# One transformer layer with 16 experts: blocks of sorted token-expert pairs in place of every expert over every token

### Which function is being tuned?

```python
x = layernorm(x + attention(x))
logits = x @ router_weight.T + router_bias
top_val, top_idx = top_k(logits, 4)
scores = zeros_like(logits).at[arange(T)[:, None], top_idx].set(softmax(top_val))
gate_up = einsum('th,ehd->etd', x, gate_up_proj) + gate_up_bias[:, None, :]
gate = minimum(gate_up[..., ::2], 7.0)
up = clip(gate_up[..., 1::2], -7.0, 7.0)
out = einsum('etd,edh->eth', (up + 1) * gate * sigmoid(1.702 * gate), down_proj) + down_bias[:, None, :]
x = layernorm(x + (out * scores.T[:, :, None]).sum(axis=0))
```

### What does the change do?

Each chosen pair of a token and an expert becomes a row of a list. While attention runs, and after it, each tile's four choices get a place in their expert's part of a table in HBM (by a matmul with a triangular matrix of ones), and GpSimd writes token number and weight there with four indirect DMAs for a tile. A count of each expert's rows, rounded up to blocks of 128, gives a table of 48 blocks: the expert and the first row of each. The expert part then goes through a fixed 47 blocks of 128 rows. For each, SyncE loads the slots and the down weights of the block's expert, GpSimd gathers 128 rows of z from HBM by an indirect DMA, TensorE transposes and multiplies them in plain fp32, and GpSimd adds the 128 output rows to one of two arrays in HBM by an indirect DMA that accumulates. Empty slots gather and add rows behind the 1024 tokens. All up weights (8 MB) are loaded during attention and stay in SBUF; TensorE picks an expert's by an address that it reads from the table. The biases are added on TensorE. In the end both arrays are loaded, added and normalised. The loop over the attention tiles is unrolled.

```diff
+BLOCKS = T * TOPK // P + E - 1
+TABLE = 48
+RING = 8
...
+        w_up = sb("w_up", [P, E, CC, 2 * D])
...
+        def ffn_sync(sp):
+            def load_slots(b):
+                row = sp.value_load(table_i[0:1, 1, b:b + 1], min_val=0, max_val=E * T)
+                sp.dma_start(slot[:, b, :], slots[bass.ds(row, P), :]).then_inc(s[f"slot_in{b % RING}"], 16)
+            def load_down(b):
+                e = sp.value_load(table_i[0:1, 0, b:b + 1], min_val=0, max_val=E - 1)
+                sp.dma_start(w_dn[b % 4][:, :, :], a["w_dn"].rearrange("e (c p) n -> p e c n", p=P)[:, bass.ds(e, 1), :, :]
+                             .rearrange("p o c n -> p (o c) n")).then_inc(s[f"w_dn_in{b % 4}"], 16)
+            sp.wait_ge(s["table_ready"], 1)
+            sp.wait_ge(s["scattered"], 16 * TOPK * TILES)
+            for b in range(RING):
+                load_slots(b)
+            for b in range(4):
+                load_down(b)
+            for b in range(RING, BLOCKS):
+                i = (b - RING) % 4
+                sp.wait_ge(s[f"z_in{i}"], 16 * ((b - RING) // 4) + 16)
+                load_slots(b)
+                if b - 4 >= 4:
+                    sp.wait_ge(s["y_done"], b - 4 - 3)
+                load_down(b - 4)
...
+            for i in range(2):
+                sp.wait_ge(s[f"added{i}"], 16 * ((BLOCKS + 1 - i) // 2))
+            for q in range(4):
+                for i in range(2):
+                    sp.dma_start(sums[i][:, 2 * q:2 * q + 2, :], accs[i][2 * q * P:(2 * q + 2) * P, :]
+                                 .rearrange("(t p) c -> p t c", p=P)).then_inc(s[f"sums_in{q}"], 16)
...
-        def unit_part(pe, k, c, h, m, kc):
...
+            def transpose_in(b):
+                pe.wait_ge(s[f"z_in{b % 4}"], 16 * (b // 4) + 16)
+                if b >= 2:
+                    pe.wait_ge(s["z_blk_ready"], b - 1)
+                for c in range(CC):
+                    m = pe.transpose(b_zt[b % 2][:, c * P:(c + 1) * P], z_in[b % 4][:, c * P:(c + 1) * P], ident[:, :])
+                m.then_inc(s["zt_done"], 1)
+            def up(b):
+                e = pe.value_load(table_i[0:1, 0, b:b + 1], min_val=0, max_val=E - 1)
+                if b >= 2:
+                    pe.wait_ge(s["gu_ready"], b - 1)
+                pe.matmul(b_gu[b % 2][:, :], choose[:, b:b + 1].broadcast_to([2 * E, P]), bias_p[:, 0:2 * D], start=True, stop=False)
+                pe.wait_ge(s["z_blk_ready"], b + 1)
+                for c in range(CC):
+                    m = pe.matmul(b_gu[b % 2][:, :], z_blk[b % 2][:, c, :],
+                                  w_up[:, bass.ds(e, 1), c, :].rearrange("p o n -> p (o n)"), start=False, stop=c == CC - 1)
+                m.then_inc(s["gu_done"], 1)
+            def transpose_hid(b):
...
+            def down(b):
+                pe.wait_ge(s[f"w_dn_in{b % 4}"], 16 * (b // 4) + 16)
+                if b >= 2:
+                    pe.wait_ge(s["y_ready"], b - 1)
+                pe.matmul(b_y[b % 2][:, 0:C], choose[:, b:b + 1].broadcast_to([2 * E, P]), bias_p[:, 2 * D:2 * D + C],
+                          start=True, stop=False)
+                pe.wait_ge(s["hid_t_ready"], b + 1)
+                for c in range(CC):
+                    m = pe.matmul(b_y[b % 2][:, 0:C], hid_t[b % 2][:, c, :], w_dn[b % 4][:, c, :], start=False, stop=c == CC - 1)
+                m.then_inc(s["y_done"], 1)
...
+            transpose_in(0)
+            for b in range(BLOCKS):
+                up(b)
+                if b >= 1:
+                    transpose_hid(b - 1)
+                if b + 1 < BLOCKS:
+                    transpose_in(b + 1)
+                if b >= 2:
+                    down(b - 2)
...
+            def weigh(b):
+                act.wait_ge(s["y_done"], b + 1)
+                if b >= 4:
+                    act.wait_ge(s[f"added{b % 2}"], 16 * (b // 2 - 1))
+                act.activation(y_out[b % 4][:, :], b_y[b % 2][:, 0:C], ACT.Copy, scale=slot[:, b, 1:2]
+                               ).then_inc(s["y_ready"], 1)
...
+            z_copy(0)
+            for b in range(BLOCKS):
+                if b >= 1:
+                    gelu(b - 1)
+                    hid_copy(b - 1)
+                if b + 1 < BLOCKS:
+                    z_copy(b + 1)
+                if b >= 2:
+                    weigh(b - 2)
...
+            for b in range(BLOCKS):
+                clip(b)
+                hidden(b)
+            for pair in range(TILES // 2):
+                finish(pair)
...
+        def scatter(pool, u):
...
+            pool.wait_ge(s["place_i_ready"], u + 1)
+            pool.wait_ge(s["top_w_ready"], u + 1)
+            for k in range(TOPK):
+                pool.indirect_dma_start(out=slots[:, :], out_offset=bass.IndirectOffsetOnAxis(ap=place_i[:, u, k:k + 1], axis=0),
+                                        in_=slot_src[:, u, k, :], in_offset=None).then_inc(s["scattered"], 16)
         def ffn_gpsimd(pool):
+            def gather(b):
+                pool.wait_ge(s[f"slot_in{b % RING}"], 16 * (b // RING) + 16)
...
+                if b >= 4:
+                    pool.wait_ge(s["zt_done"], b - 3)
+                pool.indirect_dma_start(out=z_in[b % 4][:, :], out_offset=None, in_=z_rows[:, :],
+                                        in_offset=bass.IndirectOffsetOnAxis(ap=slot[:, b, 0:1].bitcast(U32), axis=0)
+                                        ).then_inc(s[f"z_in{b % 4}"], 16)
+            def add(b):
+                pool.wait_ge(s["y_ready"], b + 1)
+                if b >= 2:
+                    pool.wait_ge(s[f"added{b % 2}"], 16 * (b // 2))
...
+                pool.indirect_dma_start(out=accs[b % 2][:, :], out_offset=bass.IndirectOffsetOnAxis(ap=slot[:, b, 0:1].bitcast(U32), axis=0),
+                                        in_=y_out[b % 4][:, :], in_offset=None, compute_op=ALU.add
+                                        ).then_inc(s[f"added{b % 2}"], 16)
...
+            for b in range(4):
+                gather(b)
+            for b in range(BLOCKS):
+                if b + 4 < BLOCKS:
+                    gather(b + 4)
+                add(b)
```

More of the change, by code:

```diff
@@ L74, in constants @@
         lo_row[g * FEAT + 2 * DH:g * FEAT + 3 * DH] = -1.0
-    small = np.concatenate([group, key_pad, lo_row, np.tile(np.arange(E, dtype=np.float32), (P, 1))], 1)
+    lanes = np.arange(P, dtype=np.float32)[:, None]
+    expert = np.tile(np.arange(E, dtype=np.float32), (P, 1))
+    upto = np.tile((np.arange(E)[None, :] <= np.arange(E)[:, None]).astype(np.float32).reshape(1, E * E), (P, 1))
+    small = np.concatenate([group, key_pad, lo_row, expert, expert * T, lanes, lanes % E, -(lanes >= E).astype(np.float32), upto,
+                            np.eye(P, TABLE, dtype=np.float32)], 1)
+    before = (np.arange(P)[:, None] < np.arange(P)[None, :]).astype(np.float32)
+    tokens = (np.arange(TILES)[None, :] * P + np.arange(P)[:, None]).astype(np.int32)
+    no_slot = np.zeros((E * T + P, 2), np.int32)
+    no_slot[:, 0] = T + np.arange(E * T + P) % P
     qk_const = np.zeros((P, QK_HEADS, DH), np.float32)
@@ L79, in constants @@
     return {"c_rope": np.ascontiguousarray(rope), "c_ident": ident, "c_mask": np.stack([mask_q, mask_k]),
-            "c_small": small, "c_qk": qk_const}
+            "c_small": small, "c_qk": qk_const, "c_before": before, "c_tokens": tokens, "c_no_slot": no_slot}
 def build(nc, a, out):
@@ L97, in build, with columns @@
         mask = sb("mask", [P, 2, 512], BF16)
[L98 to L102, removed]
+        n_small = GRP + KV + 1 + 2 * E + 3 + E * E + TABLE
+        small = sb("small", [P, n_small])
+        at = iter(range(n_small))
+        def columns(n):
+            lo = next(at)
+            for _ in range(n - 1):
+                next(at)
+            return small[:, lo:lo + n]
+        group_of, key_pad, lo_row = columns(GRP), columns(KV), columns(1)
+        expert_no, expert_row = columns(E), columns(E)
+        lane, lane_expert, lo_bias = columns(1), columns(1), columns(1)
+        upto = columns(E * E)
+        unit = columns(TABLE)
+        before_f = sb("before_f", [P, P])
+        before_b = sb("before_b", [P, P], BF16)
+        ones_b = sb("ones_b", [P, P], BF16)
+        ones_t = sb("ones_t", [TABLE, P])
         qk_const = sb("qk_const", [P, QK_HEADS, DH])
         x_res = sb("x_res", [P, TILES, C])
-        z_res = sb("z_res", [P, TILES, C])
-        zT_hi = sb("zT_hi", [P, CC, T], F32R)
-        zT_lo = sb("zT_lo", [P, CC, T], F32R)
+        z_all = sb("z_all", [P, TILES, C])
+        tokens = sb("tokens", [P, TILES], I32)
         logits = sb("logits", [P, TILES, E])
@@ L119, in build @@
         c_eps, c_minus_half, c_minus_one, c_one = (root_consts[:, i:i + 1] for i in range(4))
[L120 to L127, removed]
+        bias_f = sb("bias_f", [2 * E, 2 * D + C])
+        bias_hi = sb("bias_hi", [2 * E, 2 * D + C], F32R)
+        bias_p = sb("bias_p", [2 * E, 2 * D + C], F32R)
+        choose = sb("choose", [2 * E, TABLE], F32R)
```

(187 more changed lines are left out.)

439 lines of the change are left out of this document (187 added, 252 removed).

### What did one profiled run look like?

The page is one execution under the profiler, slowest core; times in us unless marked ns, Lnnn a source line. Parts: engine busy times, 40 slices in busy tenths (PEclk is TensorE's granted clock), DMA queues, the critical chain, the costliest instruction groups (busy, mean ns, idle before and its releaser), DMA issues.

```text
span 478.3 us, 7965 instructions
## 1 busy us (share of the span) xinstructions
PE 436.7 (91%) x2441; PEld 335.2 (70%) x2456; DVE 390.0 (82%) x690; ACT 197.9 (41%) x363; POOL 221.1 (46%) x277
## 2 busy tenths in 40 slices
PE   1898989889899988999999999999999999999983
PEld 1554646456565656888878878888888888888873
DVE  4779787787877557578988988898898898899886
ACT  0365464554656535333343333333333333333332
POOL 6344254253443350744554454454455455454434
PEclk9999999999999997799999999999999999999996
DMA  7200000400000010101201101101101101100002
GB/s 228 95 12 12 3 11 1 147 1 0 0 0 1 1 46 22 66 1 66 68 0 66 66 0 66 66 0 66 66 0 66 66 7 58 66 0 0 0 2 88
DMA packets 15620, 18.29 MB, mean 38 GB/s; under 512 B 1378, under 2 KB 11250, under 8 KB 15602
## 3 DMA queue, kind: packets, MB, share of 16 engines
q1 hardware_dynamic: 15602, 18.07, 11.4%
HBM read 17.02 MB, written 1.05 MB: 38 GB/s over the span
## 4 chain that ended last, share of the span: by engine, by line
PE 78%; DVE 14%; issue 5%; POOL 1%; ACT 1%; DMA 1%; DVEq 0%; POOLq 0%; SPq 0%; ACTq 0%
PE bank L286 37%; PE bank L311 19%; PE bank L717 5%; PE bank L683 3%; PE bank L703 2%; DVE neg_max L1001 2%; PE bank L681 2%; PE bank L701 2%; PE bank L690 2%; PE bank L652 2%; PE bank L724 1%; DVE max_rows L1011 1%; DVE max_rows L1009 1%; DVE acc L502 1%; DVE q_max L1020 1%
## 5 line engine op out<-in xcount | busy, mean ns | idle before, releaser
L564 POOL TENSOR_TENSOR hid_lo<-hid,hid_hi 128x512 fp32r<-128x512 f32 x64 | 82.8, 1294 | 146.6 <-ACT hid_hi L379 146.6
L286 PE MATMUL bank<-zT_hi,w_up_hi 128*128 128x512 f32 x256 | 102.3, 400 | 0.0
L286 PE MATMUL bank<-zT_hi,w_up_lo 128*128 128x512 f32 x256 | 101.9, 398 | 0.0
L286 PE MATMUL bank<-zT_lo,w_up_hi 128*128 128x512 f32 x256 | 101.6, 397 | 0.0
L379 ACT ACTIVATE hid_hi<-hid 128x512 fp32r<-128x512 f32 x64 | 40.4, 632 | 114.1 <-DVE hid L494 114.1
L311 PE MATMUL bank<-w_dn_hi,hid_hi 128*128 128x256 f32 x256 | 75.1, 294 | 7.9 <-issue 5.2
L311 PE MATMUL bank<-w_dn_hi,hid_lo 128*128 128x256 f32 x256 | 73.9, 289 | 0.0
L311 PE MATMUL bank<-w_dn_lo,hid_hi 128*128 128x256 f32 x256 | 73.8, 288 | 0.0
L481 DVE TENSOR_SCALAR gate<-bank,up_b 128x512 f32<-128x512 f32 x64 | 48.0, 750 | 24.6 <-DVE acc L502 20.2
L372 ACT ACTIVATE glu<-gate 128x512 f32<-128x512 f32 x64 | 40.4, 632 | 59.6 <-DVE gate L481 59.6
L486 DVE TENSOR_SCALAR up<-up 128x512 f32<-128x512 f32 x64 | 62.6, 979 | 2.2
(11 more groups left out here) (125 smaller groups left out, 670.1 us busy)
## 6 DMA issues: line engine op xcount, KB each, us to landing
w_up<-in_w_up SPq DMA_DIRECT2D x16, 512.0 KB, 3.4
w_dn<-in_w_dn SPq DMA_DIRECT2D x16, 256.0 KB, 3.6
xT<-in_x_t SPq DMA_DIRECT2D x8, 128.0 KB, 2.2
w_o<-in_w_o SPq DMA_DIRECT2D x1, 1024.0 KB, 7.8
x_res<-in_x SPq DMA_DIRECT2D x1, 1024.0 KB, 9.9
mask_f<-in_c_mask SPq DMA_DIRECT2D x1, 512.0 KB, 4.6
out<-z_res SPq DMA_DIRECT2D x1, 512.0 KB, 2.9
out<-z_res SPq DMA_DIRECT2D x2, 256.0 KB, 2.1
```

The lines of the kernel that those rows point to most:

```text
L286: mm = pe.matmul(bank[2 * h + m][:, :], w[k][:, kc, w0:w0 + P], z[:, kc, c * 512:(c + 1) * 512], start=kc == 0 and i == 0, stop=kc == CC - ...
L564: pool.tensor_tensor(hid_lo[c][:, h, :], hid[h][:, :], hid_hi[c][:, h, :].bitcast(F32), ALU.subtract).then_inc(s["hid_lo_ready"], 1)
```

### How long did it take before?

| what | value |
|---|---|
| device time, median of 3 | 479.18 us |
| span of the profiled execution | 478.3 us |
| busy TensorE, VectorE, ScalarE, GpSimd | 91%, 82%, 41%, 46% of the span |
| chain that ended last | TensorE 78%, VectorE 14%, issue 5% |
| in it, line 286 (up) and line 311 (down) | 37% and 19% |
| DMA from issue to landing: 512, 128 and 16 KB | 3.4, 2.2 and 1.9 us |
| mean DMA rate over the span | 38 GB/s |

### What happened to the run time?

The kernel now needs 5.5% less time.

The change makes the kernel faster: 453.6 us (452.43 to 455.00) against 479.66 (median of six), a ratio of 0.945, 95% interval 0.941 to 0.949. On the chip of the last three runs it took 454.6 to 456.3 us, ratio 0.946 (0.943 to 0.948).

The account below looks back on a forecast made before the run. From about 184 us on, TensorE was taken to bound the kernel. First block at 204, plus 197 for 47 blocks, 18 for the tail and 4 for routing in attention, gave 423 us, range 388 to 468.

Parts of the forecast that it names:

- The main cause of the gain: Expert part on TensorE: only chosen pairs, 37% of the rows; 47 blocks take 197 us instead of 271, 74 less.
- the gap before the first block: Between last logits at 183.9 us and first block: routing, landings, slot loads, gather and transposes last until about 204 us.
- the tail behind the last: Behind the last block: last add, reload of both sums and all final normalisation, about 18 us where 8 stood.
- The block: One expert block on TensorE: products, bias passes and transposes 3.8 us, with a register read 4.2 us.
- the reading of an fp32 matmul as four passes: Expert products on TensorE: one plain fp32 matmul counts as four passes; up 2 x 0.93, down 2 x 0.48 us.
- the two bias passes: In each expert block on TensorE: two passes that add the biases, 0.35 us together.
- a register read: In each expert block on TensorE: one register read, without a row in the table, estimated at 0.4 us.
- The strongest way to be slower: Expert blocks: two GpSimd indirect DMAs at 2.8 us each set 5.6 us a block, 489 us; slower had chance 0.10.
- the term that was put at 4 us: Inside attention: the added routing lengthens it by about 4 us.
- The clock in the gap: Before the first block: the clock should fall, as after the earlier short gap, where a pass takes 0.63 instead of 0.39 us.

Follow-up runs that it names:

- the last three runs: On another chip: all stores behind loads plus scatters in GpSimd's gaps, 440.2 us; changed kernel without six scatters, 447.7; changed kernel again, 454.6 to 456.3.

### Why was the prediction right in its direction and wrong in its size?

The prediction was 423 us with a range of 388 to 468; the time was 453.6. The direction held and the time lies in the range, but of a gain of 56 us only 26 came.

The main cause of the gain is the one that was forecast. The expert part does less TensorE work: 47 blocks at 4.15 us, 195 us, in place of 32 half experts at 8.48 us, 271 us. That is 76 us less. Of it, attention took back 24 us, and the gap before the first block and the tail behind the last about 28 beyond what the kernel before spends there; the forecast had 4 and 14. The block was put at 4.2 us, and the reading of an fp32 matmul as four passes held (188 records for 94 up products; the four records of a block start 0.43 us apart, two passes by the cost). With half of these products left out, the kernel took 436 to 441 us, the expert part 11 us less, and a block 3.5 us at the full clock. So TensorE's passes did set the pace, with GpSimd's chain of adds and gathers close under them. That the whole block came out so near is in part luck: the two bias passes, with what follows them, take 0.43 and 0.31 us, 0.74 in place of 0.35, and no gap as long as the 0.4 us that was put for a register read shows in the block; no run shows that read by itself. The strongest way to be slower, two indirect DMAs on GpSimd at 2.8 us each, was mis-sized: they take 1.59 and 0.98 us.

What left less than half of the forecast gain is above all the term that was put at 4 us: attention, with the routing in it. The last logits came 24.3 us later (208.2 instead of 183.9; 19.4 later in another execution with the same attention). The step that failed: the prediction gave the 4 us without a working and left out the in-order programs of SyncE and GpSimd, into which the change puts other work ahead of what attention waits for.

- SyncE waits until 28.9 us for presets of GpSimd and issues three clearing stores ahead of the load of tile 2 of x. GpSimd waits 7.5 us for that load, its key copy stands behind it, and TensorE waits 7.5 us for the copy. With this wait and the stores put behind the loads, alone, the last logits came at 194.6 us, 8.7 earlier than with the same attention unchanged on that chip, and the kernel took 443.6 to 446.3 us, some 9 less.
- GpSimd issues each tile's four scatters, 5.1 us, ahead of the next split of x and key copy. With the stores of z behind the loads too, nothing more was gained; with the scatters also moved into GpSimd's idle stretches TensorE waited for no key copy any more, and the last logits came at 188.4 us, 4.5 behind the kernel before, about what had been forecast for the routing. The time was then 436 to 442 us, 15 less than the changed kernel on the same chip. How much of it the scatters made is less sure than the first step: the intervals of the runs overlap, and they were on two chips.
- The long wait also cost clock: from 30 to 40 us the granted clock averages 0.77, against 1.00 in the kernel before and 1.00 with the clearing stores behind the loads. From 50 to 180 us it averages 0.95, against 1.00 before. The windows of the kernel before:

```profile
30.00:40.00 10.00, 10.00 (x59) 5.63 (x60) 8.34 (x13) 4.66 (x9) 2.31 (x5) 1.00 0.05 15
...
50.00:180.00 130.00, 119.28 (x718) 72.94 (x728) 96.83 (x209) 68.74 (x149) 55.96 (x120) 1.00 0.07 20
```

The 0.95 is not explained by the waits for the key copy, for with none of them left it is 0.96; what causes it stays open.

Two smaller terms were short as well. The gap from the last logits to the first product was put at 20 us and took 24.3: the twelve scatters behind attention go out one by one, 1.27 us each, on GpSimd. With six of them left out the gap was 17.3 us and the kernel 7 us faster, so their issue is on the path. The clock in the gap fell to 0.50, as forecast. The tail was put at 18 us behind the last block, and 26.6 us lie behind the last block's share of 4.15: 5.3 until the last add goes out, 3.9 until it has landed, 3.4 for the load of the sums, 9.7 to add and normalise all eight tiles, and 4.3 for the last stores. These are read from the trace; no run changed the tail.

The sum closes: 208.2 + 24.3 + 195.2 + 26.6 = 454.3 us, the span of the profile. Against the forecast that is +20 in attention, +4 in the gap, -2 in the blocks and +9 in the tail.

On the indirect DMAs the Trainium skill (DMA: Bandwidth & Descriptors, Anatomy of one DMA) states a fit of 2.0 us and the bytes at 436 GB/s for one DMA issued by GpSimd, which would be 2.3 us for 128 KB, by estimate. Here a gather of 128 KB landed 2.9 us after its issue (median of 47) and an accumulating add 4.1 us, so the measurement stands above the page.

### What carries over to other kernels?

Work that is added "beside" a stage joins the in-order programs of the engines that serve that stage: for each DMA or wait that is inserted, read what stands behind it on the same engine and who waits for that. A stage whose work moves from a streamed accumulator to a scatter and gather through HBM pays its latencies twice, in a gap before and a tail after, here 51 us together; count them from the first index to the first product, with the issue time of each indirect DMA.

### What did the runs show of the hardware?

An indirect DMA of 128 rows holds GpSimd for 0.96 to 0.98 us as a scatter of 8-byte rows and as a gather of 1 KB rows alike, plus 0.30 us between two, and for 1.59 us where it accumulates. The load of 128 KB that stood behind the three clearing stores in SyncE's queue reached its reader 5.6 us after its issue; such loads landed in 2.2 us (median) in the kernel before. The Trainium skill (DMA: Bandwidth & Descriptors, Queues, rings and completion order) says that descriptors of one ring are consumed in order. The delay fits with that but does not show it, since the DMA engines were 97% busy from 30 to 40 us, and sharing them could delay the load as well. In the run with half of the products TensorE was busy for 8.1 to 9.1 of each 10 us at the clock of 1.00 from 270 to 300 us, waiting in between for gathered rows (0.7 to 1.0 us at a time), and from 310 to 320 us the clock was at 0.50, the lower of its two levels, with blocks of 5.2 us in place of 3.5. So the mean pace was 3.9 us: the clock took back much of what the shorter products gave.
